# Two-layer transformer block: the last batch is normalised and routed ahead of the third batch's gating and projection, stacking is issued between tiles, and expert results are stored side by side

### Which function is being tuned?

```python
xn = layernorm(x)                                   # layer 0, "a" in the kernel
x = x + attention0(xn) + block_ffn(xn)              # 16 heads; 4 of 16 blocks a token
xn = layernorm(x)                                   # layer 1, "b" in the kernel
# linear attention, 16 heads of 16, chunks of 128 tokens
q, k = rotate(silu(xn @ Wq)), rotate(silu(xn @ Wk)); v = xn @ Wv
o = chunked_linear_attention(q, k, v)
o = o * sigmoid(xn @ Wg1 @ Wg2)
o = o * rsqrt(mean(o * o, per head) + EPS) * norm_weight
attn = o @ Wo
# mixture of experts: top 2 of 8
logits = xn @ gate_kernel
w, idx = top_k(logits, 2); w = softmax(w)
for e in the two experts of a token:
    moe += w[e] * ((silu(xn @ wi_0[e]) * (xn @ wi_1[e])) @ wo[e])
x = x + attn + moe
```

### What does the change do?

Four things are moved. Layer 0 and layer 1 of batches 0 to 2 stay as they are up to the end of batch 3's layer 0.

1. The gating, squaring, normalising and projection of batch 2 (`b_gated`, `b_squares`, `b_gated_norm`, `b_turn_cat`, `b_project`) no longer stand ahead of batch 3's routing. Batch 3 has its own root and norm first, its logits come before everything else, the matmul that counts the ranks follows the first product (`wq1`) and not the second, and batch 2's gating is worked in behind, in other buffers.
2. The addresses of the first four tiles are read before the wait for the scatter. The 12 stacking DMAs are issued as 6 after the fourth tile's load, 4 after the fifth and 2 after the sixth; before, all 12 stood between the fourth and the fifth.
3. The last batch's attention steps begin one tile later.
4. A token's two expert results are stored side by side, so that they are read back by one DMA of 4 KB runs a batch, not two of 1 KB runs.

```diff
-            for k in range(XS):
-                tile_in(k)
-            q_k_stacked1(B)
-            for k in range(XS, TILES):
-                tile_in(k)
+            for k in range(TILES):
+                tile_in(k, first_rows[k] if k < XS else tile_rows(k))
+                if k == XS - 1:
+                    stacked1(B, 0)
+                if k in (XS, XS + 1):
+                    stacked1(B, k - XS + 1)
...
-                for i in range(2):
-                    sp.dma_start(y_in[:, i, b * NJ:(b + 1) * NJ, :], ys_dram[i * NTOK + b * T:i * NTOK + (b + 1) * T, :].rearrange("(j p) d -> p j d", p=P)).then_inc(S[f"y_in{b}"], 16)
+                sp.dma_start(y_in[:, b * NJ:(b + 1) * NJ], ys_dram[2 * b * T:2 * (b + 1) * T, :].rearrange("(p j i) d -> p j i d", j=NJ, i=2)).then_inc(S[f"y_in{b}"], 16)
...
             last = B - 1
+            b_turn(last, bank[4])
             b_ready(last)
             b_logits(last, bank[0])
             b_product(last, "wq1")
-            b_product(last, "wk1")
             b_ranks(last, bank[2][:, 0:NJ * E])
             pe.wait_ge(S["seen"], B + 1)
             pe.matmul(bank[3][0:E, 0:2], seen[:, B, 0, :], consts["count"][:, 1, 0:2], start=True, stop=True).then_inc(S["counted"], 1)
-            pe.wait_ge(S["x2"], last)
+            b_product(last, "wk1")
             b_product(last, "wv1")
+            pe.wait_ge(S["n_tiles"], 1)
+            pe.matmul(bank[1][0:1, 0:2 * E], n_tiles_f[:, 0:1], consts["upto"][:, :], start=True, stop=True).then_inc(S["listed"], 1)
             pe.wait_ge(S["silu"], last * 2 + 1)
             b_inner(last)
-            pe.wait_ge(S["n_tiles"], 1)
-            pe.matmul(bank[1][0:1, 0:2 * E], n_tiles_f[:, 0:1], consts["upto"][:, :], start=True, stop=True).then_inc(S["listed"], 1)
+            b_turn_cat(last - 1, bank[4], cat_late)
             b_gate(last)
+            b_project(last - 1, bank[4])
             b_turn_qk(last)
...
             last = B - 1
+            rsqrt(NJ * H, NJ * H + NJ, B + 2)
+            b_normed(last)
+            b_gated(last - 1, o_late)
+            low_part(t1_lo, bank[4][:], t1_hi, "t1_lo", "t1_hi", B)
+            b_squares(last - 1, o_late)
+            b_mean_squares(last - 1)
             b_logits(last, bank[0])
             b_choice(last)
-            b_rotate(last)
             b_places(last, bank[2][:, 0:NJ * E])
             tile_counts()
+            rsqrt(0, NJ * H, B + 3)
+            b_gated_norm(last - 1, o_late, cat_late)
+            b_rotate(last)
+            tile_lists()
+            b_low_cat(last - 1, bank[4])
             b_rotate_k(last)
-            tile_lists()
             b_rotate_sum(last)
+            b_residual(last - 1, bank[4])
             b_parts(last)
             b_state(last)
...
-                if 3 <= k < 7:
-                    b_decay(last, 2 * (k - 3), 2 * (k - 3) + 1)
+                if 4 <= k < 8:
+                    b_decay(last, 2 * (k - 4), 2 * (k - 4) + 1)
```

More of the change, by code:

```diff
@@ L183, in build @@
         cat1 = a1[:, NJ * D:2 * NJ * D]
+        o_sb1 = a1[:, 0:NJ * D]
         ring1 = [part(5632 + 512 * i) for i in range(3)]
@@ L203, in build @@
         left = half[0:1, 1024:1024 + E]
-        y_in = part(2560, 2 * B * NJ * D).rearrange("p (i j d) -> p i j d", i=2, j=B * NJ)
+        o_late, cat_late = half[:, 512:1024], half[:, 1536:2048]
+        y_in = part(2560, 2 * B * NJ * D).rearrange("p (j i d) -> p j i d", i=2, j=B * NJ)
         made = (bank[2], bank[3])
@@ L300, in q_k_stacked, with stacked1 @@
                     stack(q_hat, Q_PARTS, s, qk_sp[:, s, 0:2 * T], HPG, "q_in")
-            def q_k_stacked1(it):
[L304 to L309, removed]
+            def stacked1(it, s):
+                name, count = (("qt_hi", 2), ("qk1_step", 2), ("qk1_sp", 1))[s]
+                sp.wait_ge(S[name], it * count)
+                if s == 0 and it > 1:
+                    sp.wait_ge(S["s1_ps"], (it - 1) * 8)
+                stack(k_hat1, K_PARTS, s, qk_sp[:, s, 2 * T:4 * T], HPG, "k1_in")
+                stack(q_hat1, Q_PARTS, s, qk_sp[:, s, 0:2 * T], HPG, "q1_in")
+            def q_k_stacked1(it):
+                for s in range(3):
+                    stacked1(it, s)
             def expert(e):
@@ L345, in tile_rows, with tile_in @@
                 return sp.value_load(row_at[0:1, k:k + 1], min_val=0, max_val=ROWS - P)
-            def tile_in(k):
+            def tile_in(k, at):
                 if k >= XS:
                     sp.wait_ge(S["xt_ps"], k - XS + 1)
-                at = tile_rows(k)
                 sp.dma_start(xs[k % XS], xs_dram[bass.ds(at, P), 0:D]).then_inc(S[f"xs_in{k % XS}"], 16)
@@ L355, in _ @@
             sp.wait_ge(S["rows"], 1)
+            first_rows = [tile_rows(k) for k in range(XS)]
             for i in range(2):
                 sp.wait_ge(S[f"scattered{i}"], 16 * 2 * NJ * (B // 2))
-            for k in range(XS):
-                tile_in(k)
-            q_k_stacked1(B)
-            for k in range(XS, TILES):
-                tile_in(k)
+            for k in range(TILES):
[4 more added lines that the diff above has]
+                    stacked1(B, k - XS + 1)
             for i in range(2):
@@ L378, in _ @@
             pool.iota(padding[:, D:ROW].bitcast(I32), [[1, 1]], base=2 * NTOK, channel_multiplier=1).then_inc(S["padding"], 1)
-            pool.iota(own[:], [[P, B * NJ], [NTOK, 2]], base=0, channel_multiplier=1).then_inc(S["own"], 1)
+            pool.iota(own[:], [[2 * T, B], [1, 2 * NJ]], base=0, channel_multiplier=2 * NJ).then_inc(S["own"], 1)
             for dst, name in ((bv_b, "bv"), (br_b, "br")):
@@ L672, in a_project, with b_turn @@
                 last.then_inc(S["out0"], 1)
-            def b_turn(b):
+            def b_turn(b, at=bank[6]):
                 pe.wait_ge(S["xn1"], b + 1)
-                transposes(bank[6], kept[b][:, :, 0, 0:D], "t1_ps")
+                transposes(at, kept[b][:, :, 0, 0:D], "t1_ps")
             def b_ready(b):
@@ L786, in b_turn_back, with b_turn_cat, b_project @@
                 last.then_inc(S["oit_ps"], 1)
-            def b_turn_cat(b):
+            def b_turn_cat(b, at=bank[7], src=cat1):
                 pe.wait_ge(S["og"], b + 1)
-                transposes(bank[7], by_tile(cat1), "gt_ps")
-            def b_project(b, hi=h_hi[:, 1, :], lo=h_lo[:, 1, :]):
+                transposes(at, by_tile(src), "gt_ps")
+            def b_project(b, at=bank[5], hi=h_hi[:, 1, :], lo=h_lo[:, 1, :]):
                 pe.wait_ge(S["g_hi"], b + 1)
@@ L796, in b_project @@
                     for c in range(NC):
-                        last = mm3(pe, bank[5][:, j * D:(j + 1) * D], tx(c, j, hi, lo), wx("wo1", c, 0, D), c == 0, c == NC - 1)
+                        last = mm3(pe, at[:, j * D:(j + 1) * D], tx(c, j, hi, lo), wx("wo1", c, 0, D), c == 0, c == NC - 1)
                 last.then_inc(S["out1"], 1)
@@ L916, in two_layers @@
                     a_start(b + 1)
-                b_turn(b)
-                b_turn_cat(b - 1)
-                b_project(b - 1)
+                    b_turn(b)
+                    b_turn_cat(b - 1)
+                    b_project(b - 1)
             for b in range(1, B - 1):
@@ L948, in _ @@
             pe.wait_ge(S["e_in"], 16 * E)
+            pe.wait_ge(S["x2"], last)
             for k in range(TILES + 2):
@@ L952, in _ @@
                     tile_hidden(k, ats[k])
-                if 3 <= k < 8:
-                    b_step(last, 2 * (k - 3))
+                if 4 <= k < 9:
+                    b_step(last, 2 * (k - 4))
                 if 1 <= k <= TILES:
@@ L962, in _ @@
                     b_inter(last)
-                if 3 <= k < 8:
-                    b_step(last, 2 * (k - 3) + 1)
-                if k == 9:
+                if 4 <= k < 9:
+                    b_step(last, 2 * (k - 4) + 1)
+                if k == 10:
                     b_turn_back(last)
-                if k == 12:
+                if k == 13:
                     b_turn_cat(last)
-                if k == 14:
+                if k == 15:
                     b_project(last)
@@ L1030, in a_project, with b_turn @@
                 copy(h_hi[:, 0, :], bank[2][:], "c_hi", ("ct_ps", b + 1))
-            def b_turn(b):
-                copy(t1_hi[:], bank[6][:], "t1_hi", ("t1_ps", b + 1))
+            def b_turn(b, at=bank[6]):
+                copy(t1_hi[:], at[:], "t1_hi", ("t1_ps", b + 1))
             def b_qkv(b):
@@ L1071, in b_attend, with b_project @@
                     b_chunk(b, j)
-            def b_project(b):
-                copy(h_hi[:, 1, :], bank[7][:], "g_hi", ("gt_ps", b + 1))
+            def b_project(b, at=bank[7]):
+                copy(h_hi[:, 1, :], at[:], "g_hi", ("gt_ps", b + 1))
             for name in EARLY:
@@ L1160, in _ @@
                     b_inter(last)
-                if k == 5:
+                if k == 6:
                     b_chunk(last, 0)
-                if k == 7:
+                if k == 8:
                     b_chunk(last, 1)
```

(62 more changed lines are left out.)

### What did one profiled run look like?

The page is one execution under the profiler, slowest core; times in us unless marked ns, Lnnn a source line. Parts: engine busy times, 40 slices in busy tenths (PEclk is TensorE's granted clock), DMA queues, the critical chain, the costliest instruction groups (busy, mean ns, idle before and its releaser), DMA issues.

```text
span 436.5 us, 6300 instructions
## 1 busy us (share of the span) xinstructions
PE 334.4 (77%) x2144; PEld 239.4 (55%) x2144; DVE 252.5 (58%) x679; ACT 149.9 (34%) x270; POOL 109.1 (25%) x122
## 2 busy tenths in 40 slices
PE   0757687788989868989986987944938499999930
PEld 0754454377784658875575972334824265666510
DVE  3466852567867795887776872475662053633216
ACT  1343124534536413447322444512122032333310
POOL 9036520015503011613001723001220022232330
PEclk9975869989969996989986985895758699999985
DMA  8958993280073300056300047051028712222017
GB/s 232 370 166 243 286 293 78 44 323 5 11 116 72 79 5 2 0 75 120 74 12 0 2 64 132 2 226 63 10 64 126 115 45 71 69 75 66 31 48 241
DMA packets 41535, 44.23 MB, mean 101 GB/s; under 512 B 8221, under 2 KB 38895, under 8 KB 41376
## 3 DMA queue, kind: packets, MB, share of 16 engines
q1 hardware_dynamic: 37616, 37.21, 34.5%
q0 software_dynamic: 2624, 5.96, 4.3%
q10 hardware_dynamic: 1264, 0.66, 0.6%
HBM read 19.19 MB, written 15.64 MB: 80 GB/s over the span
## 4 chain that ended last, share of the span: by engine, by line
PE 58%; DVE 15%; DMA 10%; ACT 6%; SPq 5%; issue 4%; POOL 2%; ACTq 0%; POOLq 0%; DVEq 0%
PE bank L224 22%; PE bank L816 8%; PE bank L834 4%; PE bank L648 4%; PE bank L637 4%; DMA ex<-in_wo 4%; DVE nm L1325 3%; DMA q_hat<-ex 3%; PE bank L600 3%; PE bank L769 2%; PE bank L485 2%; PE bank L755 2%; SPq L289 2%; DMA back<-xs_scratch 1%; PE bank L825 1%
## 5 line engine op out<-in xcount | busy, mean ns | idle before, releaser
L438 POOL TENSOR_TENSOR h_lo<-arena,h_hi 128x512 fp32r<-128x512 f32 x16 | 20.4, 1273 | 129.5 <-ACT h_hi L981 129.4
L224 PE MATMUL bank<-t_hi,w_hi 128*128 128x256 f32 x120 | 42.2, 352 | 11.3 <-ACT arena L995 6.1
L1325 DVE TENSOR_REDUCE nm<-bank 128x2 f32<-128x512 f32 x64 | 40.8, 683 | 10.4 <-PE bank L600 10.1
L412 POOL DMA_INDIRECT ys_scratch<-q_hat,back x23 | 22.6, 984 | 79.2 <-ACT q_hat L981 76.8
L1496 DVE TENSOR_TENSOR q_hat<-bank,q_hat 128x256 f32<-128x256 f32 x23 | 9.7, 423 | 54.6 <-ACT q_hat L1105 54.6
L224 PE MATMUL bank<-w_hi,h_hi 128*128 128x256 f32 x96 | 34.3, 357 | 7.6 <-DVE h_lo L1255 7.5
L981 ACT ACTIVATE arena<-bank 128x512 f32<-128x512 f32 (+2 forms) x48 | 24.3, 506 | 42.8 <-PE bank L769 12.2
L224 PE MATMUL bank<-t_lo,w_hi 128*128 128x256 f32 x120 | 37.3, 311 | 0.0
L224 PE MATMUL bank<-t_hi,w_lo 128*128 128x256 f32 x120 | 37.0, 309 | 0.0
L224 PEld LDWEIGHTS bank<-t_hi,w_hi 128*128 128x128 f32 x120 | 26.7, 223 | 14.3 <-ACT arena L995 7.6
L224 PE MATMUL bank<-w_lo,h_hi 128*128 128x256 f32 x96 | 32.0, 333 | 0.0
(11 more groups left out here) (217 smaller groups left out, 786.6 us busy)
## 6 DMA issues: line engine op xcount, KB each, us to landing
xs_scratch<-q_hat SPq DMA_DIRECT2D x9, 1028.0 KB, 15.2
q_hat<-qk_sp SPq DMA_DIRECT2D x48, 128.0 KB, 3.6
ex<-in_experts SPq DMA_DIRECT2D x8, 768.0 KB, 6.8
k_hat<-qk_sp SPq DMA_DIRECT2D x24, 128.0 KB, 3.6
arena<-xs_scratch SPq DMA_DIRECT2D x23, 128.0 KB, 2.0
ex<-in_w SPq DMA_DIRECT2D x2, 1024.0 KB, 14.3
arena<-ys_scratch SPq DMA_DIRECT2D x8, 256.0 KB, 4.5
c_decay<-in_c_decay POOLq DMA_DIRECT2D x1, 1024.0 KB, 9.3
```

The costliest lines, as they stand in the source:

```text
L224: ins = pe.matmul(dst, lhs[a], rhs[b], start=first and i == 0, stop=last and i == 2, skip_group_check=True)
L412: pool.indirect_dma_start(ys_dram, bass.IndirectOffsetOnAxis(ap=back[:, k:k + 1], axis=0), y_sb[k % 2], None, bounds_check=2 * NTOK - 1, o ...
L438: pool.tensor_tensor(out=h_lo[:, i % 2, :], in0=hm[i % 2], in1=h_hi[:, i % 2, :].bitcast(F32), op=ALU.subtract).then_inc(S["h_lo"], 1)
L1325: dve.tensor_reduce(nm[:, :, slot(h):slot(h) + 1], bank[3 * (h % 2)][:].rearrange("p (j t) -> p j t", j=NJ), AX.X, ALU.max).then_inc(S["ma ...
```

### How long did it take before?

| what | value |
| --- | --- |
| median of three runs | 436.19 us (434.69 to 439.61) |
| the profiled execution's own time | 438.29 us |
| its span | 436.5 us |
| TensorE (PE) / VectorE (DVE) / ScalarE (ACT) / GpSimd (POOL) busy | 77% / 58% / 34% / 25% |

### What happened to the run time?

Faster: a run takes 3.1% less time than it did.

| | before | after |
| --- | --- | --- |
| median of four runs | 437.19 us (434.69 to 439.61) | 423.37 us (422.89 to 425.08) |
| the profiled execution's own time | 438.29 us | 425.08 us |
| its span | 436.5 us | 423.2 us |

The ratio is 0.9691 (95% interval 0.9626 to 0.9756), 13.8 us less by the medians, 13.3 by the two traces. Layer 0 of the last batch ends half a microsecond earlier than before, and from the fourth tile's matmuls to the last tile's the two kernels take 67.8 and 67.4 us. So the gain lies ahead of the fourth tile, and a little behind the last.

A forecast was written before the change was run, and what follows sets the result against it. A chain of waits was taken to bound the kernel from layer 0's end to the fourth tile, then TensorE to the last tile. Gains of 5.5, 7.5 and 1.5 us sum to 14.5, giving 422 us, between 416 and 428.

The forecast's parts named there:

- the stacking: First to fourth tile's matmuls: 16.4 us falls to about 8.5 without the wait for the fifth tile's load; 7.5 us gained.
- the way back: Behind the last tile: half the issues and longer runs, where the first load took 4.58 us, gain 1.5 us.
- Routing to first tile: Ahead of the first tile: addresses 8 us earlier, rotation's sum only 2.2, first tile's matmuls at about 323; 5.5 us gained.
- The way to slower: First tiles: split stacks make several holes, TensorE stays at half clock for a dozen tiles; gives back 18 us, 440 us; slower 0.02.

### Why was the prediction right, and where its terms were off?

The time was forecast at 422 us (416 to 428) and came out at 423.37. The direction, the place of the gain and the sum held. Two of the three terms, the stacking and the way back, were too large, and the stacking term was put down to one part of the change where either of two parts removes most of it.

**The main cause is the earlier routing.** With the routing and the way back changed, and the stacking loads left where they were, the kernel took 425.31 us against 435.77 before: 10.5 us, most of the whole change's 13.8; the way back has 0.6 to 0.9 of it, and the routing was not run without it. Put on top of the stacking part, the same two took the kernel from 428.51 to 423.37 us, where the stacking part on top of them takes it from 425.31. The last batch no longer waits for the third batch's gating, squares and projection, and its row addresses were written 8.6 us earlier, at 304.26 us and not at 312.87. The forecast had 8. In the kernel before, the chain of waits ran from these addresses through the scatter and SyncE's queue to the fifth tile's load, whose row numbers were issued at 338.37 us and landed 5.64 us later; in the changed kernel the queue is off the chain, which runs through VectorE's rotation and TensorE.

**Routing to first tile: forecast 5.5 us, measured 5.6.** The step held that most of a routing gain is lost on the way, since TensorE turns the last batch's queries and keys ahead of the first tile and VectorE's rotation comes before that. The traces bear it out. The rotation's sum gained 3.5 us (forecast 2.2), queries and keys were turned at 315.63 us, right behind it, and the first tile's matmuls started at 322.91 where it had been 328.48 (5.0 us of it if counted from the start of the last batch's layer 0 residual, which itself came half a microsecond earlier). The 2.1 us beyond the rotation's gain come from waits of 1.80 and 0.88 us for tile loads; in the changed kernel these had landed in time, as the forecast had said they would, and one wait of 0.56 us for ScalarE was left.

**Stacking: forecast 7.5 us, measured 6.7, and most of it not the stacking's alone.** The step said that twelve stacking loads between the fourth and the fifth tile's load made a hole of 6.8 us in TensorE, and that spreading them would take it away. The hole did go: the stretch from the first tile's matmuls to the fourth's went from 16.4 to 9.7 us. But with all twelve loads put back between the two tiles, and the routing left early, the wait was 1.2 us with the addresses read ahead and 1.5 without, and in both traces an issue of SyncE that took 1.1 us longer than its like may make up most of it. The hole was a race. With the loads left together and the routing early, the load queue began 9.1 us earlier, measured from the start of the last layer 0 residual, and TensorE's first tile only 4.8, so the queue gained 4.3 us, and the stretch from the first tile to the fourth fell by as much, from 16.4 to 12.1 us. The stacking part alone, on the old routing, took the kernel from 435.77 to 428.51 us, 7.3 less. The two parts alone come to 17.8 us by the times and 18.2 by the traces, where the whole change gives 13.8 and, from that residual on, 12.8: either part removes most of the same hole. On top of the routing the stacking part is worth 1.9 us by the medians and 2.9 by the traces, and the intervals of the two times overlap. The forecast's sum came out near all the same, because its terms were successive stretches of one timeline, in which the hole is counted once whichever part removes it.

The size was off because three tiles took 9.7 us where 8.5 had been assumed. No row gave the 8.5: the 16.4 us of before without the wait of 6.8 leave 9.6. The first tile's matmuls ran wholly at half clock (granted clock 0.50 from 322.91 to 326.69 us), 3.78 us against 1.88 to 1.99 in the tiles behind it; before they took 3.16.

**The way back: forecast 1.5 us, measured 0.6 to 0.9.** The step put fewer issues and longer runs against a load of 4.58 us on the chain of waits. That load was the second batch's. The first batch's sums begin 3.4 us after the first issue in the old form and 3.5 in the new one, so neither half the issues nor the runs of 4 KB let them begin earlier; what went is a wait of 0.74 us in front of the second batch's sums. Between the two kernels the stretch from the last tile's matmuls to the end fell from 23.8 to 23.2 us. With the old way back put into the changed kernel the wait was 1.02 us, and that stretch was 24.1 us. The whole time, 422.9 us, doesn't show it. By the Trainium skill (DMA: Bandwidth & Descriptors, Specifications) transfers from 512 B on reach line rate, which runs of 1 KB and of 4 KB both are; that the first sums began no earlier agrees.

**The way to slower that the forecast named** had the stacking loads split one hole into several, and TensorE at half clock for a dozen tiles. It did not come about: no wait for a tile's load was left in the changed kernel, and the granted clock was 1.00 from 333 us to the last tile. These are the stretches of the changed kernel around its first tiles (us; busy us and instructions of each engine; granted TensorE clock; share of the DMA engines; GB/s):

```profile
core 0: us, PE busy (x) PEld busy (x) DVE busy (x) ACT busy (x) POOL busy (x), PEclk, DMA share, GB/s
316.00:323.00 7.00, 3.97 (x17) 2.80 (x15) 3.99 (x7) 3.42 (x8) 0.00 (x0) 0.50 0.60 122
323.00:333.00 10.00, 10.00 (x31) 5.50 (x32) 3.21 (x14) 2.68 (x8) 0.00 (x0) 0.79 0.89 139
333.00:345.00 12.00, 12.00 (x71) 7.28 (x70) 4.83 (x10) 3.41 (x11) 3.83 (x4) 1.00 0.35 94
```

TensorE was busy for 4.0 of the 7 us from 316 on, at a clock of 0.50 (1.2 GHz), and throughout from 323 on, a stretch in which the clock rose to 1.00 (2.4 GHz). The Trainium skill (TensorE: Matmul & The Clock Gate, Part 1) has the gate pass half of the pulses after idling; the first tile's 3.78 us against 1.88 later agrees with half.

### What carries over to other kernels?

When an engine waits for a queue, price the wait as a race: move either runner and it shrinks, so two changes that each remove it do not add, and the one that starts the queue earlier may leave little for a reordering inside the queue. Run each part alone before putting the gain down to one of them. For a transfer at the end of a chain, look at which load the last wait was for: the first consumer may long have been running.

### What was not expected of the hardware?

A single issue on SyncE's queue now and then took over a microsecond more than its like. In the changed kernel it was that of the fifth tile's row numbers, 1.42 us at 323.94 us, where others of the same line take 0.33. With the stacking loads in one piece and with the old way back it was that of the fourth tile's rows, 1.42 and 1.79 us where others take 0.33; no stacking load of the last batch had been issued yet, so a burst of them is not the cause. With the stacking part left out it was one stacking load, 1.68 us where others take 0.60. Around each of these four issues the profile has one piece of 0.02 MB on a DMA queue that it lists as instruction, and no other between the first and the fifth tile's load. In the kernel before and with the stacking part alone no issue between those two loads was long, and no such piece fell there. SyncE waiting for its own code would fit this; no run tried it.
